# S's sums and split ahead of the late bank's addition and square, and bank a ahead of u's copy, in a Strassen-like convolution and feed-forward kernel

## Chip, cores and metric

The kernel runs on one core of a Trainium2 chip. The metric is the time of one execution on the device in microseconds. The engines are TensorE (PE in the rows; PEld is its loading of weights), VectorE (DVE), ScalarE (ACT), GpSimd (POOL) and SyncE (SP), which only issues DMAs here.

## What is computed

```python
# x: (64, 64, 1024), f32; cond_128: (64, 128)
y = conv1d(x, weight, pad 4, 9 taps, 4 groups) + (cond_128 @ c_weight.T)[:, :, None] + bias[:, None]
z = y @ W.T + b                      # W: 1024 x 1024
u = einsum('bsd,edr->ebsr', y, A)    # 8 experts of rank 16: 128 columns
m = einsum('ebsr,ero,e->bso', u, B, p_scores)
gamma = minimum(0.5 * norm(z) / (norm(m) + 1e-6), 1)
out = x + z + gamma * m
```

## The kernel before

The work goes in 16 steps t of four samples, or two row tiles w of 128 rows x 1024. In step t the loop makes the convolution of step t, in four groups g, and the products z, u and m of step f = t - 1. Every matmul operand is split into a high part, copied by ScalarE into TensorE's short format, and a low part, which VectorE makes as the whole minus the high part; each product is then three matmuls (high·high, high·low, low·high).

z has four banks of PSUM, j = 2w + h, with h the half of the output columns. Six of the eight chunks of the inner dimension are multiplied in a Strassen-like form: seven products of 9 matmuls in place of eight. Their left operands are either parts of y or four sums and differences S1 to S4 of them: `sums` (VectorE, L892 to L897, four instructions into `s_raw`), `s_high` (ScalarE) and `s_low` (VectorE), each once for an even and once for an odd group (g0 = 0, 1). The sums of g0 = 1 need the transposed convolution of the last group, but not its split.

The products share banks. Bank 0 takes the first product, ScalarE passes it on to bank 1 (`pass_on(0, 1)`), and bank 0 goes on to z of w = 0. Then bank 0 is written anew with a half of the bias (`seed_e`, the bank a of the title) for the product S1·T1 (`e_seeded`), whose result ScalarE keeps (`keep_e`). Bank 2 receives bank 1 after S2·T2 and is finished late, at the end of the step. A finished z bank goes two ways: for banks 0 and 2, VectorE adds it to the rows of x (`add_z`, L924) and ScalarE squares it and sums the squares (`square_bank`, L686), the square after the addition; for banks 1 and 3, VectorE first adds `e_kept` to it into `zb` (`gather_z`, L932), GpSimd adds zb to x (`add_zb`, L1120) and ScalarE squares zb (`square_zb`, L693). m is squared by `square_m` (L701). GpSimd makes the roots of the sums (`roots`), VectorE gamma and the final multiply-add (`finish`).

Other parts named below: `differ` (GpSimd, L1110 and L1113) makes differences of x that the convolution needs, `x_high` and `x_low` split them, `seed` (ScalarE, four activations at L615) starts the even part of a convolution group from its odd part, `turn_y` (VectorE) transposes a finished group, `y_high` and `y_low` split it. `conv_odd` and `conv_rest` are TensorE's two parts of a group. `u_high` and `u_low` split u.

There is no scheduler. Each engine has one queue in the order in which its block writes it, and waits on semaphores where the code says so. The order on TensorE around the change is: `conv_rest(t, 0)`, `u(f)`, a wait for `s_lo_ready`, product S2·T2 into bank 1, a wait for `e_seeded`, product S1·T1 into bank 0, a wait for `u_lo_ready`, `conv_odd(t, 1)`. Steps 3 to 15 run the same body, steps 4 to 13 as a loop of two steps at a time; a tail behind it finishes the last step. Step 3 leaves out the late work of the step before on VectorE (`add_z(f - 1, ..., 2)`, `gather_z(f - 1, 1)`), which stands in front of the loop there.

Of the kernel before, what the change touches and what calls it, by code (L numbers as in the profile page):

```python
# [38 lines left out]
def build(nc, x, xc, rows, toep, ffn_w, ffn_b, ffn_a, ffn_bm, out):  # L39
# [9 lines left out]
    with ExitStack() as ctx:  # L49
# [96 lines left out]
        def is_step(t, *values):  # L146
            return isinstance(t, int) and t in values
# [10 lines left out]
        def half_of(v, h):  # L158
            return v[:, h * BANK:(h + 1) * BANK]
# [435 lines left out]
        def _(act):  # L595
            def copy(dst, src):
                return act.activation(dst, src, ACT.Copy)  # L597
# [13 lines left out]
            def seed(t, g):  # L611
                act.wait_ge(odd_done, odd_count(t, g))
                act.wait_ge(y_turned, group_count(t, g) - 1)
                for n in range(NB):
                    put = act.activation(conv_bank(t, g)[:, n, :, :],  # L615
                                         odd_ps[:, n, :].unsqueeze(1).to_broadcast([P, 2, I]), ACT.Identity,
                                         bias=row_add[:, g, bass.ds(t * NB + n, 1)])
                put.then_inc(conv_seeded, 1)
# [9 lines left out]
            def y_high(t, par, g):  # L628
                act.wait_ge(y_turned, 4 * t + g + 1)
                if not is_step(t, 0, 1):  # L630
                    act.wait_ge(u_done, t)
                for chunks, place in y_parts(y_hi, s_hi, t, par, g):
                    put = copy(place, turned(t, g)[:, :, chunks, :])
                put.then_inc(y_hi_ready, 1)

            def u_high(f):
                act.wait_ge(u_done, f + 1)
                if not is_step(f, 0):
                    act.wait_ge(m_done, W2 * f)
                copy(u_hi[:, :], side).then_inc(u_hi_ready, 1)  # L640

            def s_high(f, g0):
                act.wait_ge(s_steps, 8 * f + 4 * g0 - 12)
                act.wait_ge(z_done[1], f)
                copy(s_hi[:, :, :, :].rearrange("p j i (n g0 o) -> p g0 (j i) n o", n=NB, g0=2)[:, g0],
                     s_raw[:, :, :, :, :].rearrange("p j i n o -> p (j i) n o")).then_inc(s_hi_ready, 1)
# [12 lines left out]
            def pass_on(src, dst, done, f):  # L659

                act.wait_ge(done, f - 1)
                act.wait_ge(z_squared[dst], f)
                copy(z_ps[:, dst, :], z_ps[:, src, :]).then_inc(z_seeded[dst], 1)

            def seed_e(f):
                act.wait_ge(z_squared[0], f + 1)
                act.wait_ge(b_differs, 1)
                copy(z_ps[:, 0, :], half_of(b_rows, 1)).then_inc(e_seeded, 1)

            def keep_e(f):  # L670
                act.wait_ge(p5_done, f - 1)
                act.wait_ge(z_squared[3], f)
                copy(e_kept[:, :], z_ps[:, 0, :]).then_inc(e_ready, 1)
# [5 lines left out]
            def square_bank(f, j, added=True):  # L679
                w, h = divmod(j, 2)  # L680
                if added:
                    act.wait_ge(x_added[j], f + 1)
                if not is_step(f, 0):
                    act.wait_ge(norms_ready, W2 * f + w - 1)
                act.wait_ge(z_done[j], f + 1)
                act.activation(z_ps[:, j, :] if added else half_of(squares[:, :].bitcast(BF16), 0), z_ps[:, j, :],  # L686
                               ACT.Square, accum_out=ssq[:, w, 2 * h:2 * h + 1]).then_inc(z_squared[j], 1)

            def square_zb(f, w):
                act.wait_ge(zb_ready, 2 * f - 3 + w)  # L690
                act.wait_ge(norms_ready, W2 * f + w - 1)
                act.wait_ge(m_squared, W2 * f + w)
                act.activation(half_of(squares[:, :].bitcast(BF16), 0), zb[:, :], ACT.Square,  # L693
                               accum_out=ssq[:, w, 2:3]).then_inc(z_squared[2 * w + 1], 1)

            def square_m(f, w):
                act.wait_ge(z_squared[2 * w + 1], f + 1)
                if not is_step(W2 * f + w, 0):
                    act.wait_ge(m_squared, W2 * f + w)
                act.wait_ge(m_done, W2 * f + w + 1)  # L700
                act.activation(squares[:, :].bitcast(BF16), m_ps[:, :, :].rearrange("p h c -> p (h c)"), ACT.Square,  # L701
                               accum_out=ssq[:, w, 1:2]).then_inc(m_squared, 1)
# [92 lines left out]
            def step(t, par, turn):  # L795
                f = t - 1
                more = not is_step(t, LAST)
                pass_on(0, 1, p1_done, f)
                if is_step(t, 3):
                    y_high(f, par, 3)  # L800
                square_bank(f - 1, 2)
                seed(t, 0)
                s_high(f, 1)
                if not is_step(t, 3):
                    square_zb(f - 1, 1)
                square_m(f - 1, 1)
                square_bank(f, 0)
                u_high(f)
                seed_e(f)
                x_high(t, 2)  # L810
                y_high(t, 1 - par, 0)
                pass_on(1, 2, p6_done, f)
                keep_e(f)
                seed(t, 1)
                pass_on(2, 3, p7_done, f)
                seed(t, 2)
                seed_a(f + 1)
                x_high(t, 3)
                y_high(t, 1 - par, 1)
                square_zb(f, 0)  # L820
                square_m(f, 0)
                seed(t, 3)
                if more:
                    x_high(t + 1, 0)
                y_high(t, 1 - par, 2)
                s_high(t, 0)
                if more:
                    x_high(t + 1, 1)
                y_high(t, 1 - par, 3)

            loop(act, step)
            f = LAST
# [25 lines left out]
        def _(dve):  # L858
# [20 lines left out]
            def y_low(t, par, g):  # L879
                dve.wait_ge(y_hi_ready, 4 * t + g + 1)  # L880
                for (chunks, place), (_, high) in zip(y_parts(y_lo, s_lo, t, par, g), y_parts(y_hi, s_hi, t, par, g)):
                    put = rest(place, turned(t, g)[:, :, chunks, :], high)
                put.then_inc(y_lo_ready, 1)

            def sums(f, g0):

                done = 8 * f + 4 * g0 - 16
                one, two = (yt[:, s, :, :].rearrange("p n (k o) -> p k n o", k=KT) for s in (g0, 2))
                dve.wait_ge(y_turned, group_count(f, 2 + g0))
                if not is_step(4 * (2 * f + g0), 16):  # L890
                    dve.wait_ge(s_lo_ready, 2 * f + g0 - 4)
                dve.tensor_tensor(s_raw[:, S1], two[:, 0:SU], two[:, SU:PLAIN], ALU.add).then_inc(s_steps, 1)  # L892
                dve.tensor_tensor(s_raw[:, S3], one[:, 0:SU], two[:, 0:SU], ALU.subtract).then_inc(s_steps, 1)
                dve.wait_ge(s_steps, done + 1)
                dve.tensor_tensor(s_raw[:, S2], s_raw[:, S1], one[:, 0:SU], ALU.subtract).then_inc(s_steps, 1)
                dve.wait_ge(s_steps, done + 3)
                dve.tensor_tensor(s_raw[:, S4], one[:, SU:PLAIN], s_raw[:, S2], ALU.subtract).then_inc(s_steps, 1)  # L897
# [149 lines left out]
            def step(t, par, turn):  # L1047
                f = t - 1
                more = not is_step(t, LAST)
                if not is_step(t, 3):  # L1050
                    add_z(f - 1, 1 - par, 2, turn + par - 1)
                    gather_z(f - 1, 1)
                y_low(f, par, 3)
                sums(f, 1)
                x_low(t, 1)
                s_low(f, 1)
                add_z(f, par, 0, turn)
                turn_y(t, 0)
                u_low(f)
                finish(f - 1, 1 - par, 1)  # L1060
                x_low(t, 2)
                y_low(t, 1 - par, 0)
                turn_y(t, 1)
                gather_z(f, 0)
                x_low(t, 3)
                y_low(t, 1 - par, 1)
                turn_y(t, 2)
                sums(t, 0)
                finish(f, par, 0)
                y_low(t, 1 - par, 2)  # L1070
                turn_y(t, 3)
                if more:
                    x_low(t + 1, 0)
                s_low(t, 0)

            loop(dve, step)
            f = LAST
# [171 lines left out]
```

## Time and profile before

| | us |
|---|---|
| median of 3 runs | 519.28 |
| lowest, highest | 518.60, 519.28 |
| the profiled execution | 520.23 |
| its span, first to last instruction | 518.4 |
| TensorE busy | 499.0 (96%) |
| VectorE busy | 388.4 (75%) |
| ScalarE busy | 328.1 (63%) |
| GpSimd busy | 197.5 (38%) |

The profile is of one execution. Consecutive instructions of an engine overlap a little, so starts, and not durations alone, show how fast they follow each other: the 512-column matmuls start about 0.23 us apart and are listed with 0.39 to 0.40 us each. A matmul that had to wait is listed with 0.50. Step 9 of the loop, of which most rows are, has its `u(f)` from 282 us on. The bracket at the end of a row of the timeline is the idle time of the engine before it and what released it.

### The profile page before, as it was taken

To read this page: it belongs to the slowest core of one execution; us is meant where nothing else is said; L and a number is where in the kernel's file an instruction comes from. 1 tells how busy PE (TensorE), PEld (TensorE's weight loads), DVE (VectorE), ACT (ScalarE), POOL (GpSimd) and SP (SyncE) were. 2 spreads that over 40 slices of the span, in tenths; PEclk is the share of its full clock that TensorE was granted. 3 is DMA by queue.
4 is the path that set the end of the run, shared out by engine and by line. 5 is a ranking of instruction groups with operands and counts; after the bars stand their busy time and mean duration, and the time that the engine had idled before them with its cause. 6 is when DMAs were issued, how large, how long until landed. Compare 5 with 4: busy or idle time off the path is not lost.

```text
span 518.4 us, 8815 instructions
## 1 busy us (share of the span) xinstructions
PE 499.0 (96%) x2614; PEld 423.6 (82%) x2614; DVE 388.4 (75%) x626; ACT 328.1 (63%) x788; POOL 197.5 (38%) x237
## 2 busy tenths in 40 slices
PE   6779989999999999999999999999999999999994
PEld 4668878888888888888888888888888888888883
DVE  3987767949779595977969597796959779695833
ACT  6668376666676657666665766766576666657433
POOL 2575951324343423424342343444234333422203
PEclk9879999999999999999999999999999999999999
DMA  8795142242222414232241423224142312423112
GB/s 251 225 377 215 58 133 92 71 155 74 104 91 82 164 62 162 80 109 76 82 162 61 162 81 118 66 82 162 62 161 82 125 58 83 162 74 131 42 40 82
DMA packets 23286, 60.38 MB, mean 116 GB/s; under 512 B 2528, under 2 KB 3680, under 8 KB 23264
## 3 DMA queue, kind: packets, MB, share of 16 engines
q1 hardware_dynamic: 23264, 60.11, 34.0%
q8 instruction: 11, 0.18, 0.1%
q14 instruction: 11, 0.09, 0.1%
HBM read 43.32 MB, written 16.78 MB: 116 GB/s over the span
## 4 chain that ended last, share of the span: by engine, by line
PE 85%; DVE 5%; DMA 3%; issue 2%; ACT 2%; POOL 1%; SPq 1%; DVEq 0%; POOLq 0%; ACTq 0%
PE z_ps L356 58%; PE odd_side L410 9%; PE conv_ps L356 8%; PE m_ps L356 7%; PE odd_side L356 4%; DMA x_in<-in_xc 2%; DMA x_keep<-in_xc 1%; DVE y_lo L860 1%; DVE xs_lo L860 1%; ACT conv_ps L615 1%; DVE yt L876 1%; DVE toep_lo L860 0%; ACT xs_hi L597 0%; POOL x_in L1110 0%; ACT squares L693 0%
## 5 line engine op out<-in xcount | busy, mean ns | idle before, releaser
L1120 POOL TENSOR_TENSOR x_keep<-x_keep,zb 128x512 f32<-128x512 f32 x28 | 44.8, 1601 | 142.0 <-DVE zb L932 142.0
L615 ACT ACTIVATE conv_ps<-odd_side,row_add 128x128 f32<-128x128 f32 x240 | 66.6, 343 | 37.4 <-DVE yt L876 33.8
L860 DVE TENSOR_TENSOR y_lo<-yt,y_hi 128x384 fp32r<-128x384 f32 (+3 forms) x124 | 81.3, 695 | 4.4 <-ACT y_hi L597 2.4
L1110 POOL TENSOR_TENSOR x_in<-x_in 128x256 f32<-128x256 f32 x60 | 45.9, 766 | 87.3 <-DMA x_in<-in_xc 87.3
L876 DVE STREAM_TRANSPOSE yt<-conv_ps 128x512 f32<-128x512 f32 x61 | 43.4, 712 | 40.2 <-PE conv_ps L356 37.9
L356 PE MATMUL z_ps<-w_hi,y_hi 128*128 128x512 f32 x156 | 62.9, 404 | 7.9 <-DVE y_lo L860 6.9
L860 DVE TENSOR_TENSOR xs_lo<-x_in,xs_hi 128x768 fp32r<-128x768 f32 (+1 forms) x62 | 61.5, 992 | 8.5 <-ACT xs_hi L597 5.4
L356 PE MATMUL z_ps<-w_lo,y_hi 128*128 128x512 f32 x156 | 62.5, 401 | 0.0
L356 PE MATMUL z_ps<-w_hi,y_lo 128*128 128x512 f32 x156 | 62.2, 399 | 0.0
L597 ACT ACTIVATE y_hi<-yt 128x384 fp32r<-128x384 f32 (+3 forms) x124 | 45.2, 418 | 25.8 <-DVE yt L876 25.8
L597 ACT ACTIVATE xs_hi<-x_in 128x768 fp32r<-128x768 f32 (+1 forms) x62 | 52.3, 844 | 3.8 <-POOL x_in L1113 1.5
L932 DVE TENSOR_TENSOR zb<-z_ps,e_kept 128x512 f32<-128x512 f32 x28 | 19.2, 686 | 46.2 <-PE z_ps L356 45.8
L356 PE MATMUL z_ps<-t_hi,s_hi 128*128 128x512 f32 x126 | 51.7, 411 | 0.2 <-DVE s_lo L860 0.2
L356 PE MATMUL z_ps<-wc_hi,y_hi 128*128 128x512 f32 x128 | 50.1, 391 | 0.0
L356 PE MATMUL z_ps<-wc_lo,y_hi 128*128 128x512 f32 x128 | 50.0, 390 | 0.0
L356 PE MATMUL z_ps<-wc_hi,y_lo 128*128 128x512 f32 x128 | 49.8, 389 | 0.0
L356 PE MATMUL z_ps<-t_lo,s_hi 128*128 128x512 f32 x126 | 49.3, 392 | 0.0
L356 PE MATMUL z_ps<-t_hi,s_lo 128*128 128x512 f32 x126 | 49.2, 391 | 0.0
L1113 POOL TENSOR_TENSOR x_in<-x_in 128x256 f32<-128x256 f32 x60 | 46.1, 769 | 4.7
L597 ACT ACTIVATE s_hi<-s_raw 128x768 fp32r<-128x768 f32 x28 | 23.8, 851 | 37.9 <-DVE s_raw L897 37.9
L356 PEld LDWEIGHTS z_ps<-w_hi,y_hi 128*128 128x128 f32 x156 | 30.2, 193 | 14.2 <-issue 4.3
L951 DVE SCALAR_TENSOR_TENSOR x_keep<-m_ps,gamma,x_keep 128x1024 f32<-128x1024 f32 x31 | 39.8, 1284 | 1.6 <-DVE gamma L942 0.3
(155 smaller groups left out, 1301.9 us busy)
## 6 DMA issues: line engine op xcount, KB each, us to landing
x_keep<-in_x SPq DMA_DIRECT2D x32, 512.0 KB, 4.4
x_in<-in_xc SPq DMA_DIRECT2D x62, 260.0 KB, 2.7
out<-x_keep SPq DMA_DIRECT2D x31, 512.0 KB, 2.7
t_raw<-in_w SPq DMA_DIRECT2D x9, 256.0 KB, 5.5
t_raw<-in_w SPq DMA_DIRECT2D x4, 512.0 KB, 7.3
late_pieces<-in_w SPq DMA_DIRECT2D x4, 512.0 KB, 8.4
n_raw<-in_w SPq DMA_DIRECT2D x3, 256.0 KB, 6.6
x_keep<-in_xc SPq DMA_DIRECT2D x2, 260.0 KB, 7.2
```

Of the source, the lines that this page charges most:

```text
L356: mm = pe.matmul(ps, a, b, start=(first and i == 0 and k == 0), stop=(last and i == len(pairs) - 1 and k == 2), skip_group_check=seeded)
L410: mm = pe.matmul(ps, a[:, k, :], b, start=(k == 0 and n == 0), stop=(k == KT - 1 and n == 2), skip_group_check=True)
L597: return act.activation(dst, src, ACT.Copy)
L615: put = act.activation(conv_bank(t, g)[:, n, :, :], odd_ps[:, n, :].unsqueeze(1).to_broadcast([P, 2, I]), ACT.Identity, bias=row_add[:, g, ...
L860: return dve.tensor_tensor(dst, whole, high.bitcast(F32), ALU.subtract)
L876: dve.transpose(yt[:, y_slot(t, g), :, :].rearrange("p n j -> p (n j)"), conv_bank(t, g).rearrange("p n s i -> p (n s i)")).then_inc(y_tur ...
L932: dve.tensor_tensor(zb[:, :], z_ps[:, 2 * w + 1, :], e_kept[:, :], ALU.add).then_inc(zb_ready, 1)
L951: dve.scalar_tensor_tensor(x_keep[:, par, w, :], m_ps[:, :, :].rearrange("p h c -> p (h c)"), gamma[:, w:w + 1], x_keep[:, par, w, :], ALU ...
L1110: pool.tensor_tensor(first[:, :, 1:], even[:, :, 0:I], odd[:, :, 1:], ALU.subtract).then_inc(differences_ready, 1)
L1113: pool.tensor_tensor(even[:, :, 1:], even[:, :, 1:], odd[:, :, 1:], ALU.subtract).then_inc(differences_ready, 1)
L1120: pool.tensor_tensor(kept, kept, zb[:, :], ALU.add).then_inc(x_added[2 * w + 1], 1)
```

## The change

In the loop's body three things are written in another order; nothing is added or removed.

```diff
@@ ScalarE, step(t, par, turn)
                 if is_step(t, 3):
                     y_high(f, par, 3)
-                square_bank(f - 1, 2)
                 seed(t, 0)
                 s_high(f, 1)
+                square_bank(f - 1, 2)
                 if not is_step(t, 3):
                     square_zb(f - 1, 1)
                 square_m(f - 1, 1)
                 square_bank(f, 0)
+                seed_e(f)
                 u_high(f)
-                seed_e(f)
                 x_high(t, 2)
@@ VectorE, step(t, par, turn)
+                y_low(f, par, 3)
+                sums(f, 1)
                 if not is_step(t, 3):
                     add_z(f - 1, 1 - par, 2, turn + par - 1)
                     gather_z(f - 1, 1)
-                y_low(f, par, 3)
-                sums(f, 1)
                 x_low(t, 1)
                 s_low(f, 1)
                 add_z(f, par, 0, turn)
```

How the queues read. First VectorE at the start of the loop's body, before: the addition of bank 2 (L924) and zb (L932), then the two y_lo and the sums, whose fourth (L897) is the next row.

```order
L924 TENSOR_TENSOR x_keep<-z_ps,x_keep 128x512
L928 REGISTER_ALU
L932 TENSOR_TENSOR zb<-z_ps,e_kept 128x512
L880 ISA
L860 TENSOR_TENSOR y_lo<-yt,y_hi 128x4x3x16
L860 TENSOR_TENSOR y_lo<-yt,y_hi 128x4x5x16
L891 ISA
L892 TENSOR_TENSOR s_raw<-yt 128x192
L893 TENSOR_TENSOR s_raw<-yt 128x192
L894 ISA
L895 TENSOR_TENSOR s_raw<-s_raw,yt 128x192
L896 REGISTER_ALU
```

The same place of VectorE after, from the second y_lo on; the xs_lo and s_lo of the group follow.

```order
L860 TENSOR_TENSOR y_lo<-yt,y_hi 128x4x5x16
L891 ISA
L892 TENSOR_TENSOR s_raw<-yt 128x192
L893 TENSOR_TENSOR s_raw<-yt 128x192
L894 ISA
L895 TENSOR_TENSOR s_raw<-s_raw,yt 128x192
L896 REGISTER_ALU
L897 TENSOR_TENSOR s_raw<-yt,s_raw 128x192
L919 ISA
L924 TENSOR_TENSOR x_keep<-z_ps,x_keep 128x512
L928 REGISTER_ALU
L932 TENSOR_TENSOR zb<-z_ps,e_kept 128x512
```

The addition and zb have moved behind the four sums. Then ScalarE in step 3, which is written out apart from the loop and has no square of zb here, before: the square of bank 2, the seed of a convolution group, s_hi, the squares of m and of bank 0, the copy of u, the write of bank 0.

```order
L686 ACTIVATE z_ps,ssq<-z_ps 128x512
L615 ACTIVATE conv_ps<-odd_side,row_add 128x128 x4
L597 ACTIVATE s_hi<-s_raw 128x48x16
L701 ACTIVATE squares,ssq<-m_ps 128x1024
L686 ACTIVATE z_ps,ssq<-z_ps 128x512
L597 ACTIVATE u_hi<-odd_side 128x256
L597 ACTIVATE z_ps<-b_rows 128x512
```

The same place of ScalarE after.

```order
L615 ACTIVATE conv_ps<-odd_side,row_add 128x128 x4
L597 ACTIVATE s_hi<-s_raw 128x48x16
L686 ACTIVATE z_ps,ssq<-z_ps 128x512
L701 ACTIVATE squares,ssq<-m_ps 128x1024
L686 ACTIVATE z_ps,ssq<-z_ps 128x512
L597 ACTIVATE z_ps<-b_rows 128x512
L597 ACTIVATE u_hi<-odd_side 128x256
```

The square of bank 2 has moved behind the seed and s_hi, and the write of bank 0 ahead of the copy of u. TensorE's and GpSimd's queues are unchanged.

## Rows read from the trace of the kernel before

**Rows 1.** The page, busy time, share of the span and instructions per engine.

```profile
PE 499.0 (96%) x2614; PEld 423.6 (82%) x2614; DVE 388.4 (75%) x626; ACT 328.1 (63%) x788; POOL 197.5 (38%) x237
```

**Rows 2.** Waits of TensorE's weight loads: total us, times, longest us.

```profile
PEld z_ps L356 <- ACT z_ps L597: 3.2, 11, 0.3
...
PEld z_ps L356 <- DVE s_lo L860: 1.3, 6, 0.4
```

**Rows 3.** Timeline of TensorE, steps 3, 4, 9, 15: start us, us, engine, line, operation.

```profile
104.39 0.28 PE L410 MATMUL odd_side<-y_hi,a_lo 128*128 128x256 f32 x1
104.51 0.40 PE L356 MATMUL z_ps<-t_hi,s_hi 128*128 128x512 f32 x1
...
108.62 0.28 PE L356 MATMUL odd_side<-xs_hi,toep_hi 128*128 128x256 f32 x1
...
134.15 0.28 PE L410 MATMUL odd_side<-y_hi,a_lo 128*128 128x256 f32 x1
...
284.89 0.28 PE L410 MATMUL odd_side<-y_hi,a_lo 128*128 128x256 f32 x1
285.10 0.50 PE L356 MATMUL z_ps<-t_hi,s_hi 128*128 128x512 f32 x1
...
287.32 0.50 PE L356 MATMUL z_ps<-t_hi,s_hi 128*128 128x512 f32 x1
...
289.50 0.28 PE L356 MATMUL odd_side<-xs_hi,toep_hi 128*128 128x256 f32 x1
...
465.92 0.50 PE L356 MATMUL z_ps<-t_hi,s_hi 128*128 128x512 f32 x1
...
470.21 0.28 PE L356 MATMUL odd_side<-xs_hi,toep_hi 128*128 128x256 f32 x1
```

**Rows 4.** Timeline of VectorE in step 9.

```profile
277.93 0.68 DVE L924 TENSOR_TENSOR x_keep<-z_ps,x_keep 128x512 f32<-128x512 f32 x1
278.53 0.68 DVE L932 TENSOR_TENSOR zb<-z_ps,e_kept 128x512 f32<-128x512 f32 x1
279.13 1.85 DVE L860 TENSOR_TENSOR y_lo<-yt,y_hi 128x192 fp32r<-128x192 f32 x2
...
282.81 0.36 DVE L897 TENSOR_TENSOR s_raw<-yt,s_raw 128x192 f32<-128x192 f32 x1
...
284.08 0.96 DVE L860 TENSOR_TENSOR s_lo<-s_raw,s_hi 128x768 fp32r<-128x768 f32 x1
```

**Rows 5.** Timeline of ScalarE in step 9.

```profile
283.20 0.85 ACT L597 ACTIVATE s_hi<-s_raw 128x768 fp32r<-128x768 f32 x1 [2.86 <-DVE s_raw L897]
...
285.82 0.58 ACT L686 ACTIVATE z_ps<-z_ps 128x512 f32<-128x512 f32 x1
...
286.40 0.38 ACT L597 ACTIVATE u_hi<-odd_side 128x256 fp32r<-128x256 f32 x1
286.67 0.60 ACT L597 ACTIVATE z_ps<-b_rows 128x512 f32<-128x512 f32 x1
```

**Rows 6.** Timeline of GpSimd in step 9.

```profile
279.29 1.33 POOL L1120 TENSOR_TENSOR x_keep<-x_keep,zb 128x512 f32<-128x512 f32 x1 [6.87 <-DVE zb L932]
280.59 0.89 POOL L1110 TENSOR_TENSOR x_in<-x_in 128x256 f32<-128x256 f32 x1
...
297.39 1.94 POOL L1120 TENSOR_TENSOR x_keep<-x_keep,zb 128x512 f32<-128x512 f32 x1 [2.29 <-DVE zb L932]
```

**Rows 7.** Timeline of VectorE, step 3, and step 9 beside GpSimd's later addition.

```profile
95.19 0.75 DVE L860 TENSOR_TENSOR y_lo<-yt,y_hi 128x192 fp32r<-128x192 f32 x2
...
297.23 0.95 DVE L860 TENSOR_TENSOR xs_lo<-x_in,xs_hi 128x768 fp32r<-128x768 f32 x1
298.10 1.85 DVE L860 TENSOR_TENSOR y_lo<-yt,y_hi 128x384 fp32r<-128x384 f32 x2
```

**Rows 8.** Timeline of ScalarE, the seed of group 3 in step 9.

```profile
300.77 1.11 ACT L615 ACTIVATE conv_ps<-odd_side,row_add 128x128 f32<-128x128 f32 x4 [1.47 <-DVE yt L876]
```

**Rows 9.** Timeline of TensorE, its first matmul of that group's rest.

```profile
302.28 0.28 PE L356 MATMUL conv_ps<-xs_hi,toep_hi 128*128 128x256 f32 x1
```

## The prediction

> **What bounds the kernel now.** I read the busy shares first. TensorE is busy for 499.0 of 518.4 us [rows 1], so an edit to VectorE and ScalarE can only give back what TensorE loses while it waits for them. The waits come next. Two rows lie in the loop: TensorE's weight load stands behind ScalarE's write of a z bank 11 times, and behind VectorE's split of S 6 times [rows 2]. Their 3.2 and 1.3 us are only the ends of the stalls, since the pipeline has to fill again, so I sized them by start times of matmuls instead.
>
> Take the 18 matmuls of the products S2·T2 and S1·T1, from their first to the first of `conv_odd(t, 1)`. In step 3 they take 104.51 to 108.62, which is 4.11 us. In step 9 they should begin 0.12 us after the last matmul of u (the spacing of 104.39 and 104.51), at 285.01, and `conv_odd` begins at 289.50: 4.49 us. There the first starts late (285.10, where s_lo ends at 285.04) and the tenth, which waits for `e_seeded`, starts at 287.32, where ScalarE's write of the bank ends at 287.27 [rows 3 to 5]. The loss is 0.38 us in a step.
>
> A check over the whole loop: undisturbed, one period runs from 104.51 to 134.27 (134.15 plus 0.12), 29.76 us. From 104.51 to the same place of step 15 at 465.92 are 12 periods and 361.41 us; 12 times 29.76 is 357.12. So 4.29 us are lost on the way, and step 15 adds 0.18 (465.92 to 470.21 is 4.29, less 4.11) [rows 3]. Together **4.47 us**. That is the whole of what the change can win; nothing else in the loop stops TensorE for long.
>
> Step 3 is nearly the experiment itself: it leaves out `add_z` and `gather_z` ahead of `y_low` and `sums` (the code skips them at t = 3), and it has no stall.
>
> **The change on VectorE.** The two moved instructions are the addition of bank 2 and zb, 277.93 to 279.21 in step 9 [rows 4], 0.60 us each from start to start. Nothing is added. More is won than these 1.28 us. GpSimd's addition of zb starts at 279.29, the moment zb is there, and its differences at 280.59 [rows 6]. The y_lo that lies beside them takes 1.85 us, while the same pair of instructions takes 0.75 us at 95.19, with GpSimd idle [rows 4, 7]. Now nothing runs on GpSimd while `y_low` and `sums` do. Counting on the clock of step 9: y_lo 277.93 to 278.68; four sums of at most 0.36 us, to 280.1; before, the last of them ended at 283.17 [rows 4]. Addition and zb end at 281.4 (0.60 plus 0.68).
>
> What is put at risk is the split of S, which now lies beside GpSimd's addition of zb. The trace has this very order elsewhere: zb, then xs_lo at 297.23, then GpSimd's addition, which lasts 1.94 instead of 1.33 us and ends at 299.33, while the next VectorE work, y_lo, is done at 299.95, 0.62 us later [rows 6, 7]. So xs_lo goes first, GpSimd second, and the next VectorE instruction is held until GpSimd is through. Copied to the new place: xs_lo starts at 281.3, GpSimd ends 2.10 us after that (297.23 to 299.33), at 283.4, and s_lo takes its 0.96 us: **284.35**. Unheld it would be 283.2. TensorE asks at 285.01, so the forecast leaves 0.65 us and the stall before S2·T2 is gone.
>
> The Trainium skill has this as a rule ("SBUF — State Buffer", "SBUF: two separate sides"): a VectorE instruction with two SBUF inputs and a GpSimd instruction that reads SBUF take a shared port pair by lock, and the loser "fully blocks". It speaks against this change, since it puts the S split behind a whole GpSimd instruction; the rows of 297.23 to 299.95 agree with it. By the rule s_lo comes at 284.35, without it at 283.2, and the saving is the same either way.
>
> **The change on ScalarE.** `seed(t, 0)` moves ahead of the square; it waits for the odd part of the convolution, which TensorE has done early in the step, and takes 1.11 us [rows 8], so it is over before S is summed. `s_high` then starts at 280.1 instead of 283.20. The square of bank 2 (0.6 us) stands behind it, and the squares of zb and m behind that. From the start of s_hi to the first bank's square are 2.62 us now [rows 5]; with 0.6 more ScalarE is free at 283.3. The square of bank 0 then waits for VectorE: s_lo 284.35, addition 285.0. Square to 285.6, write of the bank (`seed_e`, 0.60 us [rows 5]) to **286.2**. TensorE wants it 2.06 us after 285.01, at 287.07. The stall before S1·T1 is gone too, with 0.87 us over. Were `u_high` still ahead, its 0.27 us (286.40 to 286.67) would move this to 286.5, still in time: the second edit is cover, and I price it at nothing by itself. u_hi comes at 286.2 where it came at 286.40, so the split of u and `conv_odd(t, 1)` behind it lose nothing.
>
> **What else each queue is moved past.** Bank 2's square comes some 2.5 us later, and bank 2 is written again only after S2·T2, 287 us and later. GpSimd's addition of zb ends at 283.4 instead of 280.62; its consumer is the last multiply-add of the output, behind u_lo, after 286.5. Its two differences of at most 0.89 us each come after s_lo, to 286.2, and the x_hi that needs them stands behind u_hi at 286.5: this is the nearest of the new neighbours, and a few tenths there cost ScalarE time but not TensorE, which next needs a seed of ScalarE one product after `conv_odd(t, 1)` at 289.50. SyncE's load of group 3 waits for xs_lo of group 1, which comes earlier (282.3, where s_lo behind it started at 284.08 before); no load and no store comes later. The closest slack left is the seed of group 3: ScalarE ends it at 301.88 and TensorE starts on it at 302.28 [rows 8, 9]. It hangs on TensorE's own work of the same half step, so it keeps its 0.4 us when the period shrinks.
>
> **The sum.** The profiled execution takes 520.23 us for a span of 518.4; less 4.47 is 515.8. The median of the runs is 519.28, 0.95 below the profiled one; less 4.47 is **514.8 us**, 0.86% less.
>
> **Rivals.**
> 1. Half of it. One of the two stalls stays, because the split or the write of the bank still comes at the very edge (with a delay of over 0.65 or 0.87 us against my clock), or TensorE runs into one of the slacks of 0.4 us in each step. For it: margins of less than 1 us in a chain of ten instructions. Against it: step 3, where nothing stops. Time: 519.3 less 2.2, 517.1.
> 2. No change. GpSimd gets in ahead of xs_lo as well: addition of zb 1.33, xs_lo 0.95, one difference 0.89, s_lo 0.96 after 281.3 gives 285.4. TensorE loses 0.4 us before S2·T2 and nothing after it, as much as now. Against it: the rows of 297.23 show xs_lo first, since it starts in the moment in which zb ends while GpSimd still has a semaphore to see. Time: 519.3.
> 3. Slower. GpSimd gets in every time, both differences ahead of s_lo: 286.3. TensorE then loses 1.3 us in a step where it lost 0.38, times 12 is 11 us: 530. It decides in favour of slower once s_lo ends after 285.4. For it: the 1.85 us of y_lo show that VectorE is held by GpSimd in this stretch already. Against it: that y_lo loses 1.10 us (1.85 less 0.75), less than the one GpSimd instruction beside it (1.33), and s_lo would have to lose three.
> 4. The stalls are not of S and the bank but TensorE's own between products: then nothing changes. Step 3 has the same products and loses nothing, so this goes in with case 2.
>
> **Chances.** Forecast 0.76, half 0.10, no change 0.08, slower 0.06. The forecast's own range is 514.0 to 515.8 (the runs of before lie 0.7 us apart, and a tenth of a stall may stay in some steps). To hold 8 in 10 the range reaches towards the half case: 513.9 to 517.2. A measurement of this kernel can tell about 0.2%, 1 us, from no change; so faster 0.86, same 0.08, slower 0.06.
>
> **What would show it.** In the trace after: the rows of TensorE waiting for the z bank of ScalarE and for s_lo gone; the 18 matmuls in 4.11 us in every step, the period 29.76 to 29.78 us; y_lo ahead of the sums at 0.75 us, each sum at 0.36; GpSimd's addition of zb at 1.94 us instead of 1.33, with s_lo held behind it; s_lo done 0.6 us before TensorE wants it and the bank 0.9 us. A new row of TensorE waiting, for a convolution seed or for u_lo, or s_lo longer than 2 us, would show me wrong.

## The result

| | before | changed |
|---|---|---|
| median, us | 518.73 (6 runs) | 515.60 (6 runs) |
| lowest, highest | 517.76, 519.28 | 514.43, 516.65 |
| profiled execution, us | 520.23 | 515.69 |
| its span, us | 518.4 | 513.9 |

The ratio is 0.9939, with a 95% interval of 0.9922 to 0.9955: the kernel is faster, by 3.1 us between the medians. The forecast was 514.8 us and 4.47 us less. Between the two profiled executions it is 4.5 us.

### The profile page after: what moved, and what is told of

It reads as the page before. It is cut to its first block, busy times and chain, and to the rows that moved or that the text cites. A ratio compares the mean times of both kernels' runs of the same rounds, so it can differ in the third digit from the quotient of the medians.

```text
span 513.9 us, 8815 instructions
## 1 busy us (share of the span) xinstructions
PE 494.4 (96%) x2614; PEld 423.9 (82%) x2614; DVE 374.0 (73%) x626; ACT 330.9 (64%) x788; POOL 210.2 (41%) x237
## 4 chain that ended last, share of the span: by engine, by line
PE 89%; DMA 3%; DVE 3%; ACT 2%; issue 1%; POOL 1%; SPq 1%; POOLq 0%; DVEq 0%; ACTq 0%
PE z_ps L356 59%; PE odd_side L410 9%; PE conv_ps L356 8%; PE m_ps L356 8%; PE odd_side L356 4%; DMA x_in<-in_xc 2%; DMA x_keep<-in_xc 1%; DVE xs_lo L860 1%; ACT conv_ps L615 1%; DVE toep_lo L860 0%; DVE yt L876 0%; POOL x_in L1110 0%; ACT squares L693 0%; DVE y_lo L860 0%; ACT y_hi L597 0%
## 5 line engine op out<-in xcount | busy, mean ns | idle before, releaser
L1120 POOL TENSOR_TENSOR x_keep<-x_keep,zb 128x512 f32<-128x512 f32 x28 | 52.0, 1857 | 162.1 <-DVE zb L932 162.1
L1110 POOL TENSOR_TENSOR x_in<-x_in 128x256 f32<-128x256 f32 x60 | 52.0, 867 | 93.9 <-DMA x_in<-in_xc 93.9
L860 DVE TENSOR_TENSOR y_lo<-yt,y_hi 128x384 fp32r<-128x384 f32 (+3 forms) x124 | 67.6, 585 | 3.6 <-DVE x_keep L951 2.1
L932 DVE TENSOR_TENSOR zb<-z_ps,e_kept 128x512 f32<-128x512 f32 x28 | 19.2, 686 | 46.2 <-PE z_ps L356 45.8
L356 PE MATMUL z_ps<-t_hi,s_hi 128*128 128x512 f32 x126 | 49.4, 392 | 0.0
L1113 POOL TENSOR_TENSOR x_in<-x_in 128x256 f32<-128x256 f32 x60 | 46.2, 771 | 4.7
L860 DVE TENSOR_TENSOR s_lo<-s_raw,s_hi 128x768 fp32r<-128x768 f32 x28 | 39.8, 1420 | 1.0 <-ACT s_hi L597 0.9
```

The source lines that it names most:

```text
L356: mm = pe.matmul(ps, a, b, start=(first and i == 0 and k == 0), stop=(last and i == len(pairs) - 1 and k == 2), skip_group_check=seeded)
L860: return dve.tensor_tensor(dst, whole, high.bitcast(F32), ALU.subtract)
L932: dve.tensor_tensor(zb[:, :], z_ps[:, 2 * w + 1, :], e_kept[:, :], ALU.add).then_inc(zb_ready, 1)
L1110: pool.tensor_tensor(first[:, :, 1:], even[:, :, 0:I], odd[:, :, 1:], ALU.subtract).then_inc(differences_ready, 1)
L1113: pool.tensor_tensor(even[:, :, 1:], even[:, :, 1:], odd[:, :, 1:], ALU.subtract).then_inc(differences_ready, 1)
L1120: pool.tensor_tensor(kept, kept, zb[:, :], ALU.add).then_inc(x_added[2 * w + 1], 1)
```

## The profile after

The page of the changed kernel, first the busy times, then three groups (busy us and mean ns of one):

```profile
PE 494.4 (96%) x2614; PEld 423.9 (82%) x2614; DVE 374.0 (73%) x626; ACT 330.9 (64%) x788; POOL 210.2 (41%) x237
...
L1120 POOL TENSOR_TENSOR x_keep<-x_keep,zb 128x512 f32<-128x512 f32 x28 | 52.0, 1857 | 162.1 <-DVE zb L932 162.1
...
L860 DVE TENSOR_TENSOR y_lo<-yt,y_hi 128x384 fp32r<-128x384 f32 (+3 forms) x124 | 67.6, 585 | 3.6 <-DVE x_keep L951 2.1
...
L860 DVE TENSOR_TENSOR s_lo<-s_raw,s_hi 128x768 fp32r<-128x768 f32 x28 | 39.8, 1420 | 1.0 <-ACT s_hi L597 0.9
```

TensorE does the same 2614 matmuls with 4.6 us less [rows 1]: its waits in the loop were short enough to be covered by the listed durations of the matmuls around them. VectorE does the same instructions with 14 us less, and GpSimd with 13 us more: for the most part, holding has gone from one to the other. On the page of before, y_lo took 695 ns on average and the addition of zb 1601. s_lo, 918 to 960 ns in every one of its 28 cases before, is now 1420 on average.

The waits of TensorE's weight loads, longest in total first:

```profile
PEld conv_ps L356 <- ACT conv_ps L615: 5.3, 6, 2.0
PEld z_ps L356 <- issue: 3.4, 1, 3.4
PEld z_ps L356 <- POOL w_lo L1125: 3.2, 1, 3.2
```

Both rows of [rows 2] are gone. Behind 104 us, the first S2·T2 of step 3, the trace lists no wait of TensorE at all; what remains lies before it.

TensorE in the step that answers to [rows 3], last matmul of u, first of S2·T2, first of S1·T1, first of `conv_odd(t, 1)`:

```profile
282.88 0.28 PE L410 MATMUL odd_side<-y_hi,a_lo 128*128 128x256 f32 x1
283.00 0.40 PE L356 MATMUL z_ps<-t_hi,s_hi 128*128 128x512 f32 x1
...
285.07 0.39 PE L356 MATMUL z_ps<-t_hi,s_hi 128*128 128x512 f32 x1
...
287.11 0.28 PE L356 MATMUL odd_side<-xs_hi,toep_hi 128*128 128x256 f32 x1
```

The first product starts 0.12 us after the last matmul of u, none is listed with 0.50 us, and the 18 matmuls take 4.11 us where they took 4.49 from the same point. The chain of work, whose pieces are put some 0.17 us later, shows the same 4.11 us in every step from 3 to 15, of which these are the first and the last:

```profile
104.61 4.11 PE z_ps L356 x18
...
461.73 4.11 PE z_ps L356 x18
```

VectorE in the same step, answering to [rows 4]. To compare the clocks, add 2.01 us: S2·T2 is due at 283.00 here and was due at 285.01.

```profile
275.38 0.75 DVE L860 TENSOR_TENSOR y_lo<-yt,y_hi 128x192 fp32r<-128x192 f32 x2
276.05 0.35 DVE L892 TENSOR_TENSOR s_raw<-yt 128x192 f32<-128x192 f32 x1
...
276.97 0.36 DVE L897 TENSOR_TENSOR s_raw<-yt,s_raw 128x192 f32<-128x192 f32 x1
277.25 0.68 DVE L924 TENSOR_TENSOR x_keep<-z_ps,x_keep 128x512 f32<-128x512 f32 x1
277.85 0.68 DVE L932 TENSOR_TENSOR zb<-z_ps,e_kept 128x512 f32<-128x512 f32 x1
278.45 0.95 DVE L860 TENSOR_TENSOR xs_lo<-x_in,xs_hi 128x768 fp32r<-128x768 f32 x1
279.31 2.05 DVE L860 TENSOR_TENSOR s_lo<-s_raw,s_hi 128x768 fp32r<-128x768 f32 x1
281.29 0.68 DVE L924 TENSOR_TENSOR x_keep<-z_ps,x_keep 128x512 f32<-128x512 f32 x1
```

y_lo is at 0.75 us in place of 1.85, the sums are at 0.35 to 0.36. s_lo is held, 2.05 us instead of 0.96, and still ends at 281.36, 1.64 us before TensorE wants it. GpSimd beside it, answering to [rows 6]:

```profile
278.61 1.94 POOL L1120 TENSOR_TENSOR x_keep<-x_keep,zb 128x512 f32<-128x512 f32 x1 [7.93 <-DVE zb L932]
280.50 1.36 POOL L1110 TENSOR_TENSOR x_in<-x_in 128x256 f32<-128x256 f32 x1
```

GpSimd waits for xs_lo and then holds s_lo until 280.55; its first difference waits in turn for s_lo, 1.36 us instead of the 0.89 of before. This is the order that [rows 7] had at 297.23.

ScalarE, answering to [rows 5]:

```profile
276.28 1.11 ACT L615 ACTIVATE conv_ps<-odd_side,row_add 128x128 f32<-128x128 f32 x4 [1.23 <-PE odd_side L356]
277.36 0.85 ACT L597 ACTIVATE s_hi<-s_raw 128x768 fp32r<-128x768 f32 x1
278.12 0.58 ACT L686 ACTIVATE z_ps<-z_ps 128x512 f32<-128x512 f32 x1
...
282.14 0.58 ACT L686 ACTIVATE z_ps<-z_ps 128x512 f32<-128x512 f32 x1 [1.49 <-DVE x_keep L924]
...
282.86 0.60 ACT L597 ACTIVATE z_ps<-b_rows 128x512 f32<-128x512 f32 x1
283.40 0.37 ACT L597 ACTIVATE u_hi<-odd_side 128x256 fp32r<-128x256 f32 x1
```

The seed runs in what was idle time, s_hi follows the sums at once, and bank 0 is written by 283.46, 1.61 us before TensorE wants it at 285.07.

## The experiments

Two questions were open. Which of the edits carries the saving, and is it the moved instructions or GpSimd's hold on VectorE? And why do the medians differ by 3.1 us where the traces differ by 4.5?

For every kernel the table gives the start of the first undisturbed S2·T2 (step 3, "head"), the twelve periods from there to the same place of step 15, and the span less the head. The three are worked out from TensorE's timeline: start of S2·T2, or where it was due, 0.12 us after the last matmul of u. Each ratio is to the kernel before as it was measured beside that kernel, with medians of 518.73 to 519.46 us, so a ratio says more than the difference of two medians from different rows.

| kernel | median, us | ratio, 95% interval | head | 12 periods | span less head |
|---|---|---|---|---|---|
| before, first profile | 518.73 | | 104.51 | 361.41 | 413.89 |
| before again | 519.52 | 0.9992 to 1.0012 | 103.73 | 361.38 | 413.97 |
| changed | 515.60 | 0.9922 to 0.9955 | 104.45 | 357.11 | 409.45 |
| changed again | 515.63 | 0.9906 to 0.9933 | 104.84 | 357.15 | 409.46 |
| bank a and u_hi swapped alone | 518.30 | 0.9970 to 0.9989 | 103.98 | 359.64 | 412.12 |
| changed, without the swap | 515.75 | 0.9916 to 0.9945 | 104.43 | 357.14 | 409.47 |
| VectorE's edit alone | 526.55 | 1.0116 to 1.0153 | 104.58 | 368.11 | 420.42 |
| ScalarE's edits alone | 524.08 | 1.0067 to 1.0098 | 104.61 | 365.46 | 418.59 |
| before, thin addition of zb | 515.30 | 0.9900 to 0.9928 | 105.19 | 357.12 | 409.41 |
| changed, 1.8 us more ahead | 524.77 | 1.0080 to 1.0111 | 104.66 | 365.06 | 418.24 |
| changed, 0.6 us more ahead | 515.27 | 0.9910 to 0.9942 | 104.63 | 357.12 | 409.47 |
| changed, s_low ahead too | 515.61 | 0.9921 to 0.9946 | 104.24 | 357.14 | 409.46 |

### The two kernels once more

No edit.

> The kernel before, once more, for its spread. The change saved 4.5 us between the two profiled executions but 3.1 us between the medians. Theory A: the profiled execution of before (520.23) was an unlucky one of the same kernel, and another profile shows a span of 516 to 517.5 us, with the same loop (periods of 30.1 to 30.2 us, some without a stall) and the rest in the steps that have none, or in the head. Rival: every execution of before has the 4.4 us of stalls in the loop, the span is 518.4 again, and the median of the changed kernel is high by something outside the loop.

> The changed kernel once more, for its spread and a second profile. Theory: the loop's saving is fixed at 4.4 to 4.5 us (13 periods of 29.76 us, no loss before any product), and what makes medians differ from that is the head, up to the first S2*T2 of step 3, which took 103.7 to 104.6 us in the six profiles so far; so the ratio comes out between 0.991 and 0.994 and the span less that head is 409.4 to 409.5 us again. Rival: the changed kernel loses 1 us somewhere in other executions than the profiled one, and a second profile shows periods over 29.8 us.

Before: 519.52 us, span 517.7. The loop and the tail are the same within 0.08 us; the head was 0.78 us shorter. So theory A holds as to the place, the head, but the span is above the 516 to 517.5 us that it gave, and the loop loses its 4.3 us in stalls again, as the rival said. Changed: 515.63 against the 519.46 measured beside it, ratio 0.992, and 409.46 us behind the head again, with all its 13 products undisturbed. The saving behind the head is 4.4 to 4.5 us in every pairing of these profiles. The head is not quite the same code in both kernels, since ScalarE's new order begins in step 3, at about 98 us. But that part doesn't matter: from the matmul that starts at 71.14 us in the first profile of before to the first S2·T2 are 33.35 to 33.37 us in all twelve profiles. The head's 103.7 to 105.2 us differ ahead of that, in code that none of the edits touches, and they move a single profile by as much as a third of the whole saving.

### Bank a ahead of u's copy, alone

```diff
@@ ScalarE, step, in the kernel before
                 square_bank(f, 0)
+                seed_e(f)
                 u_high(f)
-                seed_e(f)
```

> Only seed_e ahead of u_high, the rest as before. Theory: the write of bank 0 comes 0.27 us earlier in each step, at 287.0 on the clock of step 9, before TensorE wants it at 287.14, so the loss before S1*T1 (0.19 us a step) goes and that before S2*T2 (0.19 us) stays: 2.0 to 2.2 us of 518.7, so 516.6, period 29.95 to 30.0 us. Rival: the edit is only cover and changes nothing, 518.7.

518.30 us, ratio 0.998: about 1 us faster than the 519.34 measured beside it, half of what the theory said. In the trace the loop wins 1.8 us (361.41 to 359.64 over the periods). Of the two rows of [rows 2] the one for ScalarE's bank has shrunk, from 3.2 us in 11 waits to this:

```profile
PEld z_ps L356 <- DVE s_lo L860: 1.5, 7, 0.4
PEld z_ps L356 <- ACT z_ps L597: 1.3, 7, 0.2
```

The row for s_lo stays. In step 9's place the bank is written 0.13 us before the tenth matmul starts instead of 0.05, and that matmul is listed with 0.42 us instead of 0.50: nearly in time, but not quite. So the theory was wrong in that the whole loss before S1·T1 would go. What the run shows is that the bank's part shrinks with ScalarE's edit and the part of s_lo does not. The edit is more than cover where VectorE's order is the old one.

### The change without the swap

```diff
@@ ScalarE, step, in the changed kernel
                 square_bank(f, 0)
-                seed_e(f)
                 u_high(f)
+                seed_e(f)
                 x_high(t, 2)
```

> The change without its swap: VectorE's sums ahead and ScalarE's square behind s_hi as in the changed kernel, but u_high ahead of seed_e as before. Theory: bank 0 is written at 283.75 in place of 283.46 on the clock of the changed kernel's step 9, TensorE wants it at about 284.5, so nothing is lost: same time as the changed kernel, 515.6, period 29.76 us. Rival: the swap carries half of the gain: 517.2.

515.75 us and 357.14 us for the periods, the changed kernel's. With the sums ahead, the swap is worth nothing that can be seen: the bank is written 0.64 to 0.99 us before it is wanted in steps 4 to 15 without it.

### VectorE's edit alone

```diff
@@ VectorE, step, in the kernel before
+                y_low(f, par, 3)
+                sums(f, 1)
                 if not is_step(t, 3):
                     add_z(f - 1, 1 - par, 2, turn + par - 1)
                     gather_z(f - 1, 1)
-                y_low(f, par, 3)
-                sums(f, 1)
```

> Only VectorE's order changed, ScalarE as before. ScalarE's square of bank 2 then waits for an addition that ends at 280.6 instead of 278.6 on the clock of step 9, and the seed of the convolution group behind it ends near 282.3, where TensorE wants it at 281.4. Theory: TensorE waits 0.9 us in each of 12 steps before conv_rest(t, 0) and its two old stalls go: 518.7 - 4.4 + 11 = 525, period 30.6 to 30.7 us. Rival: ScalarE's order doesn't matter and the time is that of the changed kernel, 515.6.

526.55 us, 7.2 slower than the 519.34 measured beside it and 1.5 over the theory. ScalarE, in its timeline:

```profile
279.73 0.58 ACT L597 ACTIVATE z_ps<-z_ps 128x512 f32<-128x512 f32 x1
283.28 0.58 ACT L686 ACTIVATE z_ps<-z_ps 128x512 f32<-128x512 f32 x1 [2.97 <-DVE x_keep L924]
...
283.86 1.11 ACT L615 ACTIVATE conv_ps<-odd_side,row_add 128x128 f32<-128x128 f32 x4
```

And TensorE's waits:

```profile
PE conv_ps L356 <- ACT conv_ps L615: 11.3, 14, 1.6
```

ScalarE idles 2.97 us before the square of bank 2, for the addition, the seed queues behind it, and TensorE waits for the seed: 11.3 us, where the changed kernel has 3.3 in this row. The old stalls before the S products are gone, but a worse one has come. ScalarE's square has to move with VectorE's addition.

### ScalarE's edits alone

```diff
@@ ScalarE, step, in the kernel before
-                square_bank(f - 1, 2)
                 seed(t, 0)
                 s_high(f, 1)
+                square_bank(f - 1, 2)
...
                 square_bank(f, 0)
+                seed_e(f)
                 u_high(f)
-                seed_e(f)
```

> ScalarE's order changed, VectorE's as before. S is then summed late (283.2 on the clock of step 9 before) and the square of bank 2, which stood ahead of it, comes behind s_hi. Bank 0 is written at 287.8 instead of 287.27, where TensorE wants it at 287.14: a loss of 0.65 instead of 0.19 us before S1*T1. Theory: 12 times 0.45 us slower than before, 524, period 30.6 us. Rival: ScalarE's edit helps alone (seed earlier, bank 0 ahead of u_hi): 517 to 518.

524.08 us, as the theory had it. S is late, so the square behind it makes bank 0 late. TensorE's weight loads:

```profile
PEld z_ps L356 <- ACT z_ps L597: 7.9, 11, 0.8
...
PEld z_ps L356 <- DVE s_lo L860: 1.4, 6, 0.4
```

The stall before S1·T1 has grown from 3.2 [rows 2] to 7.9 us in this row, that before S2·T2 is as before.

### GpSimd's addition of zb cut down

```diff
@@ GpSimd, add_zb, in the kernel before
-                pool.tensor_tensor(kept, kept, zb[:, :], ALU.add)
+                pool.tensor_tensor(kept[:, 0:1], kept[:, 0:1], zb[:, 0:1], ALU.add)
```

> The kernel before, with GpSimd's addition of zb cut to one column of 512, so x lacks most of the zb halves; nothing is moved. Theory: much of VectorE's lateness is not the 1.28 us of the moved instructions but GpSimd beside y_lo and the sums. With the addition short, y_lo takes 0.75 to 0.9 us instead of 1.85, s_lo ends about 1.1 us earlier, both stalls go and the time is that of the changed kernel, 515 to 516, period 29.76 us. Rival: the moved instructions are what counts, and this gives less than 1 us: 518.5 or more.

515.30 us, ratio 0.9914, periods of 29.76 us: the whole saving, with nothing moved. The kernel leaves out most of an addition, so it shows a time and is no version to use. VectorE:

```profile
274.69 0.68 DVE L924 TENSOR_TENSOR x_keep<-z_ps,x_keep 128x512 f32<-128x512 f32 x1
275.30 0.68 DVE L932 TENSOR_TENSOR zb<-z_ps,e_kept 128x512 f32<-128x512 f32 x1
275.89 0.75 DVE L860 TENSOR_TENSOR y_lo<-yt,y_hi 128x192 fp32r<-128x192 f32 x2
...
279.63 0.96 DVE L860 TENSOR_TENSOR s_lo<-s_raw,s_hi 128x768 fp32r<-128x768 f32 x1
```

y_lo directly behind zb takes 0.75 us once GpSimd's addition is short. So without GpSimd's long additions the old order has no stall.

But the edit shortens both additions of a step, and the other one holds VectorE as well: the y_lo behind it takes 0.75 us where it took 1.85 [rows 7]. Of the 3.19 us by which s_lo ends earlier against the start of S2·T2, 1.98 are won ahead of the row at 274.69 (it starts 9.06 us before S2·T2 is due, where it started 7.08 before) and 1.21 behind it, where y_lo and the sums stand. s_lo was late by at most 0.31 us in any step of before, so by this sum the 1.21 us alone would do; the run did not take the two apart.

The change takes GpSimd's addition away from y_lo and the sums by moving what releases it. What the moved 1.28 us of VectorE would give with the hold left in place was not tried. By the same sum they too would do, an estimate: 1.28 us is more than 0.31.

### How much room there is

```diff
@@ VectorE, step, in the changed kernel (3 or 1 in place of n)
                 more = not is_step(t, LAST)
+                for i in range(n):
+                    dve.tensor_reduce(pad[:, i:i + 1], b_rows[:, 0:BANK], mybir.AxisListType.X, ALU.add)
                 y_low(f, par, 3)
```

> The changed kernel with three reductions of 128x512 in VectorE's queue ahead of y_low, 1.8 us more in each step (they write to a tile of their own). In the changed kernel s_lo ends 1.04 to 1.97 us before TensorE wants it. Theory: so the split of S still sets the edge and 1.8 us ahead of it bring a stall back, of 0 to 0.9 us in a step and 0.6 on average: 515.6 + 7 = 522 to 523, with waits of TensorE for s_lo in most steps. Rival: the room is larger than the trace says (GpSimd's hold on s_lo shrinks by as much, since it has moved out of the way): under 517.

> The changed kernel with one reduction of 128x512 ahead of y_low, 0.6 us more of VectorE in each step. In the changed kernel s_lo ends 1.04 us or more before TensorE wants it in every step. Theory: 0.6 us fit into that, the period stays 29.76 us and the time 515.6. Rival: the room isn't real, and the time is 2 us or more longer (one third of what 1.8 us ahead of y_low cost, 9 us, is 3: 518.7).

With 1.8 us more, 524.77 us, over the 522 to 523 of the theory: most periods are 30.6 to 30.7 us. TensorE's waits:

```profile
PE z_ps L357 <- DVE s_lo L861: 5.3, 9, 0.6
...
PEld z_ps L357 <- ACT z_ps L598: 1.8, 10, 0.2
```

S2·T2 starts 0.74 to 0.77 us late in nine of the steps, 0.19 in two and on time in one, what 1.8 us leave over rooms of 1.04 to 1.97. With 0.6 us more, 515.27 and 29.76. So the room before S2·T2 is real, over 0.6 and under 1.8 us, and the split of S is what would stop TensorE next. The kernel with 1.8 us more is 9.1 us slower than the changed one measured beside it. A step with a late start of 0.74 us loses 0.91 in all: the 18 matmuls lose another 0.17, of which 0.11 follow the late start itself (the two steps in which the bank comes 0.28 us early lose no more) and the rest goes with the bank, which comes late behind s_lo and has the second row.

### s_low out of GpSimd's way

```diff
@@ VectorE, step, in the changed kernel
                 sums(f, 1)
+                x_low(t, 1)
+                s_low(f, 1)
                 if not is_step(t, 3):
                     add_z(f - 1, 1 - par, 2, turn + par - 1)
                     gather_z(f - 1, 1)
-                x_low(t, 1)
-                s_low(f, 1)
```

> The changed kernel with x_low and s_low ahead of the late bank's addition and zb as well. s_lo is then out of the way of GpSimd's addition of zb: it takes 0.96 us instead of 2.05 and ends 2.2 us earlier. Theory: TensorE waits for nothing in the loop already, so the time stays 515.6 (ratio to before 0.991 to 0.994), and y or x splits later in the step may be held instead. Rival: what is left of the forecast saving is lost to this hold, and the time falls by another 0.5 to 1 us, to 514.8.

515.61 us, the same. s_lo is at 0.96 us and ends at 279.59, where S2·T2 starts at 282.82: a room of 3.2 us instead of 1.64.

```profile
278.63 0.96 DVE L860 TENSOR_TENSOR s_lo<-s_raw,s_hi 128x768 fp32r<-128x768 f32 x1
```

That is more room and no time: 409.46 us behind the head in both. The hold on s_lo takes nothing from the saving. No version has less than 409.4 us behind the head.

## Why the prediction was right, and where it was off

**What bounds the kernel.** Right. All that changed is TensorE's waiting before two products; in the new trace the twelve periods take 357.11 us where 357.12 was the undisturbed time.

**The size.** The step "together 4.47 us" holds in the traces: 4.44 us behind the head between the first profiles (413.89 less 409.45), 4.51 between the second. The step that took the same 4.47 us off the median was too generous: it came to 3.1 us (2.3 to 4.0 by the interval) and, the second time, 519.46 less 515.63, to 3.8 (3.5 to 4.9 from its ratio). The forecast of 514.8 is 0.8 below the measured 515.60. It started from 519.28, the median of three runs; from 518.73, that of six, the same subtraction would have been 1.3 off. The profiled execution of before, at 520.23, was high among that kernel's times (517.8 to 520.6), while the changed kernel's profile, at 515.69, was at its median.

What became of the rest, 0.6 to 1.3 us, is open. One reading puts it in the head. Take the spans less head, and 1.8 us around the span, from medians measured together: for the head 103.0 us are left before and 104.35 changed the first time, 103.8 and 104.4 the second. No cause is known for that: the profiles overlap (103.73 and 104.51 against 104.45 and 104.84) and they differ only ahead of 71 us, where the code is the same. Another reading is that the loop of before loses less in other executions than in the two profiled ones. In each of the two, step 5 has no stall before either product, and with the swap alone, which does not touch VectorE, two more steps had none before S2·T2. No run here tells these two apart, or either from chance.

**S's split beside GpSimd.** The mechanism and the order came out as copied from [rows 7]: xs_lo first, GpSimd's addition at 1.94 us, s_lo held. The time of s_lo, forecast at 284.35 on the clock of before, was 283.37 (281.36 plus 2.01), so the room was 1.64 us in this step instead of 0.65. Of the 0.98 us of difference, 0.30 come from the way to xs_lo, with four times 0.36 us for the sums where they start 0.26 to 0.39 us apart; 0.14 come from xs_lo to the end of s_lo; and 0.54 come from y_lo, which starts that much earlier. These 0.54 are not the rule: the last two sums of the group before (L895, L897) are listed with 0.35 and 0.69 us here where they had 0.80 and 0.79. In 16 of the 24 steps from 4 to 15 of the two profiles the room is 1.02 to 1.10 us; the tightest step has 1.04 in the first profile and 0.83 in the second. The sum was off to the safe side.

One sign that the prediction named for being wrong did appear: "s_lo longer than 2 us". s_lo takes 2.04 to 2.06 us in the loop. The sign was badly set, since the forecast's own times, xs_lo from 281.3 for 0.87 us and s_lo done at 284.35, already make s_lo 2.2 us long.

The rule of the Trainium skill that was weighed ("SBUF — State Buffer", "SBUF: two separate sides") is borne out in both directions here: y_lo drops from 1.85 to 0.75 us when GpSimd is elsewhere, and s_lo rises from 0.96 to 2.05 when GpSimd's addition comes to lie beside it. The prediction let it speak against the change. The hold came as forecast and cost TensorE nothing, since the room was larger.

**What is won on VectorE.** "More is won than these 1.28 us" was right, but understated. In step 9 the sums end 1.84 us before S2·T2 is due in the kernel before and 5.67 in the changed one, 3.8 us earlier, and 3.3 earlier in most steps. Besides y_lo, two of the sums had been longer in the kernel before, while GpSimd's differences ran beside them from 280.59 to 282.29; they take 0.35 us each now:

```profile
280.90 0.80 DVE L892 TENSOR_TENSOR s_raw<-yt 128x192 f32<-128x192 f32 x1
281.62 0.89 DVE L893 TENSOR_TENSOR s_raw<-yt 128x192 f32<-128x192 f32 x1
```

Thinning GpSimd's additions alone gave the whole saving. The sum put the hold beside the 1.28 us as an extra; by the times of that run it is large enough to carry the whole.

**ScalarE.** The swap as mere cover was right for the changed kernel (515.75 without it) but not for the kernel before, where it wins 1 us by itself. The bank was written by 285.47 on the clock of before (283.46 plus 2.01) where 286.2 was forecast, with 1.61 us over instead of 0.87; s_lo's earlier end, by 0.98 us, accounts for that. The step on the seed only said that it would be "over before S is summed". It named no price for leaving it behind the square, and there the prediction missed the strongest coupling of the change: without it, the time is 526.55.

**The rivals.** No change and slower needed GpSimd to get in ahead of xs_lo; in both profiles of the changed kernel it never did, in any step from 4 to 15. The prediction had the kernel slower once s_lo ends 0.4 us after TensorE asks. With the padding it ends 0.7 us after in nine of twelve steps, and the kernel is slower than before (524.77 against 519.46), so the direction holds and the exact point was not tried. The half case needed the split or the bank at its edge, or a new stall in each step; the nearest rooms were 0.83 and 0.80 us, and no new wait of TensorE has come up in the loop.

## What to carry to other kernels

Where an engine's lateness ends at the bottleneck, look beside its instructions as well as at them: an instruction that takes two and a half times its usual time may be held by another engine, as y_lo was here, and moving what releases that other engine can bring the rest forward by more than the moved work. Move the consumers in the other queues along with it: here each engine's half alone made the kernel 4.6 and 7.2 us slower, both together 3 to 4 us faster. And look for an undisturbed step in the trace before: it gives the size of all stalls at once.

## What the runs showed of the hardware

A stall of TensorE costs more than its wait. When S2·T2 starts late, its first matmul is listed with 0.50 us instead of 0.40 and the next starts 0.33 to 0.34 us after it instead of 0.24. The 18 matmuls then take 4.22 us with one such stall (the padded kernel, in the two steps whose bank comes 0.28 us early) and about 4.4 with two (most steps of before), against 4.11.

Where instructions of VectorE and GpSimd hold each other in these rows, they take turns, one instruction each. In step 9 of the changed kernel these are xs_lo at 0.95 us, GpSimd's addition at 1.94 with some 0.6 of it spent waiting (it takes 1.27 to 1.35 where xs_lo is not beside it), s_lo at 2.05 with 1.1 spent waiting, and GpSimd's difference at 1.36 with 0.7 (0.64 at 263.78 in the kernel before). The waiting is listed inside the durations and not as idle time. The change hardly alters the busy time of the two engines together (585.9 us before, 584.2 after), but VectorE has 14 us less of it and GpSimd 13 more: the order decides who of them is held.
